# Adding the head shifts of q and k on GpSimd, and one table set for logarithm and exponential

## The edit

The scaling of the variances by 1/16 with the addition of epsilon, ahead of the logarithm on VectorE, goes into the logarithm's own scale and bias on ScalarE. The Newton step still needs the scaled variance, so VectorE computes it later, in the head normalization after the logarithm. The addition of the shifts, the last step of the normalization, moves from VectorE to GpSimd, behind the residual and ahead of the clearing of the shift columns. ScalarE loads the table set `natural_log_exp_and_others` once, ahead of the attention stages.

```diff
+        epsilon = sb("epsilon", [P, 1])
...
+            nc.gpsimd.memset(epsilon[:, :], EPS)
...
+            def head_shift(n, k):
+                if k != "A":
+                    return
+                pool.wait_ge(s_qkn, at(n, 1, 1))
+                nc.gpsimd.tensor_tensor(qk[:, :, :, :], qk[:, :, :, :],
+                                        shifts[:, :, :].unsqueeze(2).to_broadcast([P, 2, C, D]),
+                                        ALU.add).then_inc(s_qkb, 1)
...
                     residual(plus(n, 1), 1 - u, kf)
+                    head_shift(plus(n, 1), kf)
                     clear_shift(plus(n, 1))
...
-                act.wait_ge(s_hve, at(n, 1, 1))
-                nc.scalar.activation(hrstd[:, :], hvar[:, :], ACT.Ln).then_inc(s_hln, 1)
+                act.wait_ge(s_hvar, at(n, 1, 1))
+                nc.scalar.activation(hrstd[:, :], hvar[:, :], ACT.Ln, bias=epsilon[:, 0:1],
+                                     scale=1.0 / HD).then_inc(s_hln, 1)
...
             act.wait_ge(s_zero, 1)
+            nc.scalar.preload_act_table_set("natural_log_exp_and_others")
             run_steps(act, step)
...
-                dve.wait_ge(s_hvar, at(n, 1, 1))
-                V.tensor_scalar(hvar[:, :], hvar[:, :], 1.0 / HD, EPS, ALU.mult, ALU.add).then_inc(s_hve, 1)
...
+                dve.wait_ge(s_hln, at(n, 1, 1))
+                V.tensor_scalar(hvar[:, :], hvar[:, :], 1.0 / HD, EPS, ALU.mult, ALU.add).then_inc(s_hve, 1)
+                dve.wait_ge(s_hve, at(n, 1, 1))
                 dve.wait_ge(s_hrstd, at(n, 1, 1))
...
-                dve.wait_ge(s_qkn, at(n, 1, 1))
-                V.tensor_tensor(qk[:, :, :, :], qk[:, :, :, :],
-                                shifts[:, :, :].unsqueeze(2).to_broadcast([P, 2, C, D]),
-                                ALU.add).then_inc(s_qkb, 1)
```

## The computation

```python
h = concat([patches(x) @ W_tok.T, txt], axis=1)
n = layernorm(layernorm(h), ln_g, ln_b)
q, k, v = split_heads(n @ W_qkv + b_qkv)
q = (q - mean(q)) * rsqrt(var(q) + 1e-5) * qn_g + qn_b
k = (k - mean(k)) * rsqrt(var(k) + 1e-5) * kn_g + kn_b
o = softmax(q @ k.T * 0.25) @ v
h = h + o @ W_proj + b_proj
h = h + ffn(layernorm(h))      # a second attention and an MLP, each in two halves of the batch
```

## Where the time went without the edit

| | |
|---|---|
| median of three runs | 2613.42 us (2575.37 to 2614.51) |
| profiled execution | 2595.95 us, span 2594.0 us |
| TensorE busy | 2265.3 us (87%) |
| VectorE busy | 1893.6 us (73%) |
| ScalarE busy | 1379.7 us (53%) |
| GpSimd busy | 795.7 us (31%) |
| mean granted clock of TensorE, as a share of full speed | 0.928 |

### Its profile

One profiled execution on the slowest core, in us unless ns is written; L12 is line 12 of the kernel. 1 busy time (PEld: TensorE's weight loads), 2 busy tenths in 40 slices (PEclk: granted clock), 3 DMA queues, 4 the chain that ended last, 5 costly groups with the idle time before them and its releaser, 6 DMA issues.

```text
span 2594.0 us, 71026 instructions
## 1 busy us (share of the span) xinstructions
PE 2265.3 (87%) x27392; PEld 1526.0 (59%) x27392; DVE 1893.6 (73%) x4276; ACT 1379.7 (53%) x2530; POOL 795.7 (31%) x791
## 2 busy tenths in 40 slices
PE   5498888889888888899999999999998688988988
PEld 3255555555555555556666566566665466766666
DVE  5767777676777777776676666666675599888887
ACT  0366666566666666655556555555555233444444
POOL 1222222222222222222222222222121365555554
PEclk9789889898889999999999998998998699999999
DMA  2000000000000000000000000000000122111110
GB/s 68 10 15 24 14 17 24 14 23 14 16 16 23 22 18 18 19 20 29 18 20 26 18 29 20 20 27 18 18 20 13 55 70 73 57 41 39 35 39 17
DMA packets 50286, 69.93 MB, mean 27 GB/s; under 512 B 5136, under 2 KB 29200, under 8 KB 50192
## 3 DMA queue, kind: packets, MB, share of 16 engines
q1 hardware_dynamic: 50192, 68.62, 8.1%
HBM read 41.66 MB, written 26.94 MB: 26 GB/s over the span
## 4 chain that ended last, share of the span: by engine, by line
PE 59%; issue 14%; DVE 9%; ACT 9%; POOL 8%; DMA 0%; ACTq 0%; POOLq 0%; DVEq 0%; SPq 0%
PE bank L1257 15%; PE bank L1147 14%; PE bank L1166 7%; PE bank L1295 5%; POOL probs L510 4%; PE bank L1313 4%; PE bank L1169 4%; PE bank L1326 3%; ACT probs L626 3%; PE bank L1145 3%; DVE negmax L950 2%; DVE hvar L894 2%; POOL resb L498 2%; ACT sq L580 1%; POOL rstd L488 1%
## 5 line engine op out<-in xcount | busy, mean ns | idle before, releaser
L950 DVE TENSOR_REDUCE negmax<-bank 128x3 f32<-128x492 f32 (+1 forms) x768 | 480.0, 664 | 276.0 <-PE bank L1257 268.3
L626 ACT ACTIVATE probs<-bank 128x492 f32<-128x492 f32 (+1 forms) x768 | 410.9, 591 | 61.0 <-PE bank L1257 58.9
L1257 PE MATMUL bank<-kT,qT 64*128 64x164 f16 (+3 forms) x3072 | 279.2, 247 | 117.6 <-DVE negmax L950 80.8
L1257 PE MATMUL bank<-qT,kT 64*128 64x164 f16 (+3 forms) x3072 | 306.6, 243 | 63.9 <-ACT probs L626 48.9
L712 ACT ACTIVATE gT<-bank,b_fc 128x384 f32<-128x384 f32 x384 | 200.3, 577 | 240.5 <-PE bank L1440 229.4
L1257 PEld LDWEIGHTS bank<-kT,qT 64*128 64x128 f16 (+3 forms) x3072 | 143.8, 100 | 267.5 <-DVE negmax L950 140.6
L1257 PEld LDWEIGHTS bank<-qT,kT 64*128 64x128 f16 (+3 forms) x3072 | 156.7, 99 | 210.9 <-ACT probs L626 150.4
L510 POOL TENSOR_TENSOR probs<-gT,probs 128x384 f16<-128x384 f32 x192 | 179.7, 936 | 230.3 <-DVE probs L1075 229.6
L1461 PE MATMUL bank<-w_fc,probs 128*128 128x192 f16 (+2 forms) x3456 | 220.1, 223 | 16.2 <-POOL probs L510 16.2
L460 POOL TENSOR_TENSOR os_<-on,os_ 128x192 f16<-128x192 f32 x64 | 35.0, 547 | 644.5 <-ACT os_ L646 644.5
L1461 PEld LDWEIGHTS bank<-w_fc,probs 128*128 128x128 f16 x3456 | 207.8, 98 | 31.0 <-DVE outb L1064 17.2
(11 more groups left out here) (202 smaller groups left out, 4370.4 us busy)
## 6 DMA issues: line engine op xcount, KB each, us to landing
h_scratch<-outb SPq DMA_DIRECT2D x32, 288.0 KB, 2.1
hin<-h_scratch SPq DMA_DIRECT2D x32, 288.0 KB, 2.8
x_scratch<-outb SPq DMA_DIRECT2D x32, 288.0 KB, 2.1
x2in<-x_scratch SPq DMA_DIRECT2D x32, 288.0 KB, 2.8
h1in<-h_scratch SPq DMA_DIRECT2D x32, 288.0 KB, 3.1
hin<-in_txt SPq DMA_DIRECT2D x32, 192.0 KB, 2.4
out<-outb SPq DMA_DIRECT2D x32, 192.0 KB
patches<-in_patches SPq DMA_DIRECT2D x32, 100.0 KB, 2.2
```

The costliest lines, as they stand in the source:

```text
L626: nc.scalar.activation(probs[0:rows, c, heads_of(g), :], SE[t % 2][0:rows, 0:HG * SEQ].rearrange("p (h s) -> p h s", h=HG), ACT.Exp).then_ ...
L950: V.tensor_reduce(out=negmax[0:rows, c, heads_of(g)], in_=SM[t % 2][0:rows, 0:HG * SEQ].rearrange("p (h s) -> p h s", h=HG), op=ALU.max, a ...
L1257: last = mm(bank_of[t % 2][q:q + m, cols], lhs[r:r + BLK, h // 2, o:o + m], rhs[r:r + BLK, h // 2, SEQ * b:SEQ * (b + 1)], start=True, sto ...
```

## Measured

Slower: a run takes 4.5% more time than it did.

The change makes the kernel slower: 2706.56 us (median of 10 runs, 2697.56 to 2723.12) against 2607.12 us before (median of 10 runs, 2575.37 to 2620.8), a ratio of 1.0453 with a 95% interval of 1.0404 to 1.0503. The profiled execution took 2701.65 us.

A forecast was written before the change was run, and what follows sets the result against it. The prediction took VectorE's score maxima and ScalarE's exponentials to set the pace in 32 attention pairs; 32 x (1.5 - 1.3), some 6 us slower, gave 2618 us, between 2580 and 2650.

The forecast's parts named there:

- the sum: Over the attention stage's 32 pairs: exponentials 1.5 us later less maxima 1.3 us earlier, some 6 us slower.
- The gain at the maxima: On VectorE in each attention pair: without the variance scaling there, maxima, shift and projection start about 1.3 us earlier.
- The delay by GpSimd: Ahead of ScalarE's rounding of k: adding the shifts takes 2.62 us on GpSimd, 1.26 us more than on VectorE.
- The scaling's new place: Ahead of the normalization on VectorE: the scaling there delays rounding and exponentials by an estimated 0.2 to 0.3 us.
- The table loads: On ScalarE: removing the loads, 1.28 us each, saves nothing, as ScalarE then idles 3.18 us for TensorE.
- The larger loss that the prediction named: Another wait before the projection swallows the maxima's gain; GpSimd's addition 1.9 us late: 61 us lost; over 2% slower: 0.11.

## Afterwards

### Why the prediction was wrong

**What the change costs.** The main cause of the 99 us is TensorE's clock. The addition of the shifts takes 2.64 us on GpSimd instead of 1.36 on VectorE; ScalarE, which works in order, stands for it ahead of the rounding of k; TensorE stands 2.01 us for the exponentials behind that rounding; and then its clock falls from 2.4 to 1.2 GHz. It stays there for 10 us or more (mostly 13.7 or 17.1) in all 31 stretches from one pair's rounding of k to the next in the first attention, instead of in 8 of them. Such a stretch takes 35.57 us instead of 32.05. With only TensorE's idle stretch filled by ten matmuls that nobody needs, GpSimd as slow and ScalarE waiting as long, the kernel took 2623.16 us, 1.24% over the kernel before instead of 4.53%, and the mean clock over most of the first attention was 0.89 instead of 0.79 (0.90 before). So about 3.3 of the 4.5 per cent go with TensorE's idle stretch and the clock behind it; the remaining 1.2 were not taken apart.

**The step that failed** is the sum: 1.5 us for later exponentials less 1.3 us for earlier maxima, 32 times, some 6 us slower. (On the 2613.42 us that it started from, this makes 2620 us; 2618 was written.) It took these two changes of time as all there was and left TensorE's speed as it had been. That a wait of TensorE moves from the maxima to the exponentials is no even exchange. Behind the 2.0 us for the maxima, before the change, 3.4 us at the lower level followed in most pairs; behind the 2.0 us for the exponentials, after it, 13.7 or 17.1. The profile before had shown what the lower level costs: pairs of 35.8 us at a mean clock of 0.76 beside pairs of 31.1 us at 0.95. The prediction didn't look at pairs one by one.

**The gain at the maxima was right in size.** 1.3 us earlier were forecast with the scaling out of the way, and the wait was 0.64 us instead of 2.04. With the addition of the shifts back on VectorE and the rest of the change kept, pairs at the upper level took 29.1 us instead of 30.8, the better clock behind the shorter wait included. But that kernel as a whole took 2620.84 us, 1.04% more than before, as 23 of 31 pairs lost 10 us or more to the lower level.

**The delay by GpSimd was right in size.** 1.26 us more were forecast for the addition, and 1.28 were measured; ScalarE's wait was 1.74 us where exponentials 1.5 us later were forecast. At one level of the clock that part of the forecast holds: with TensorE's idle stretch filled, a pair wholly at the upper level took 30.4 us, and with the addition back on VectorE 29.1, so the addition's move costs 1.3 us a pair there.

GpSimd's two-input addition is 2.64 / 1.36 = 1.9 times as long as VectorE's. The Trainium skill, in "GPSIMD Engine Reference", section "Engine selection", calls GpSimd about twice as slow for elementwise operations with two inputs; the trace agrees.

**The scaling's new place was about right.** A delay of 0.2 to 0.3 us had been estimated for it. The instruction itself takes 0.81 us in the head normalization after the change, as it stands beside GpSimd's residual addition there and ends with it. That is not the delay: with the shifts on VectorE and the scaling moved on to a place where GpSimd does nothing, it took 0.21 us, but the Newton step then stood beside the residual addition and took 0.99 us. ScalarE's wait for k fell from 0.5 to 0.3 us by this, so the scaling's place makes about 0.2 us of it; the other 0.3 us stood in no term of the forecast. That last kernel took 2588.33 us, level with before (0.9962, 0.9887 to 1.0036).

**The table loads were right.** They are gone, 64 ScalarE instructions fewer, and nothing got faster by it: ScalarE idles 3.10 us for TensorE behind the logarithm, as it idled 3.18 before. No run took the loads away alone.

**The larger loss that the prediction named**, 2674 us, was to come by another way: the maxima's gain swallowed by another wait, and GpSimd's addition slowed by VectorE. Neither happened. VectorE is held up by GpSimd instead (the variance step of the next pair took 1.64 us beside the addition, 0.24 before), but that isn't the loss: with no shifts on GpSimd and the same wait made by an idle copy on ScalarE, the kernel took 2692.25 us, and with the shifts on GpSimd and TensorE kept busy it took 2623.16.

**That it is the moved addition** and not another part: with only the addition moved to GpSimd, on the kernel before, the time was 2732.45 us (1.0638 of before); with only the addition put back, on the kernel after, it was 2620.84 (1.0104).

The Trainium skill, in "TensorE: Matmul & The Clock Gate", section "HAM oscillation — how this bites in real kernels", tells of a kernel that idles between tiles and pays for the lower clock anew in every tile, where waits for DMA make the idling. The trace here agrees in the pattern, once in each of 31 pairs, with waits of 2.01 us for ScalarE.

### What to carry to other kernels

Where TensorE has short waits, cut the trace into periods and read the granted clock and the length of each; if periods at the lower clock are longer already, as 35.8 us beside 31.1 here, price a change that lengthens a wait of TensorE by them too, and not by the wait alone. An operation moved to a slower engine costs what stands in order behind its reader: here a rounding that waits on ScalarE held back exponentials that didn't need it. Two changes in time of equal size and opposite sign did not cancel here, as TensorE idled in another place afterwards. And the length of an instruction that another engine holds up is not its delay: taken away, the next one stood in its place.

### What the runs showed of the hardware that was not expected

- Ten added matmuls of 128x384 in a wait made the kernel faster by about 3.3% of the time before, with a mean clock of 0.89 instead of 0.79.
- How long the clock stays down differs by place: 3.4 us after a wait of 2.0 us for the maxima, 13.7 or 17.1 us after one of 2.0 us for the exponentials, where TensorE was busy 13.54 of 13.70 us and yet stayed at the lower level.
- Small differences go with large ones: with k about 0.5 us late (and the maxima earlier) 23 of 31 pairs lost 10 us or more, with k in time 8; how much of it is k's lateness stays open. Removing work from a wait (the earlier maxima) gave no time in the mean, since pairs at the upper level became 1.7 us shorter and rarer.
- The kernel before varies with the clock as well: of 13 executions on one chip the fastest took 2564.05 us at a mean clock of 0.942, the slowest 2628.19 us at 0.913.
- A VectorE scaling of 72 elements per partition took 1.32 us beside GpSimd's multiplication, 0.81 to 0.97 us beside its residual addition, and 0.21 us alone.
